# A decoder layer on one core: the first token tile rounded ahead of the weights, the expert's weights scaled in one go, its roundings and row maxima in each other's places

## What was changed

At the launch ACT rounds tile 0's tokens ahead of weights 0 and 1. In tile 8 POOL scales all four row blocks of the expert's weights behind its rotations. On ACT, `qT_out(g + 1)` goes ahead of `deviation` at a batch's end. On DVE, the row maxima of the expert's first layer move behind `mask_state(g, 1)` of tiles 8 and 9, where its roundings were, and its roundings, with the clamps, move to the heads of tiles 9 and 10, ahead of `mask_state(g, 1)`. No instruction is added or taken away.

```diff
--- before.py
+++ after.py
@@ -491,8 +491,6 @@
 
             for g in range(TILES):
                 jobs = {where: j for j, where in JOBS.get(g, [])}
-                if g == 8:
-                    scale_weights(0, (0, 1))
                 if g == 13:
                     scale_weights(1, (0, 1))
                 if has_next(g):
@@ -501,7 +499,7 @@
                 if 0 in jobs:
                     split_up(jobs[0], 0)
                 if g == 8:
-                    scale_weights(0, (2, 3))
+                    scale_weights(0, range(TT))
                 if g == 13:
                     scale_weights(1, (2, 3))
                 residual(g)
@@ -646,9 +644,9 @@
                 act.wait_ge(var_ready, PRIMED + b + 1)
                 act.activation(rstd[:, 1, :], rstd[:, 0, :], ACT.Sqrt).then_inc(std_ready, 1)
 
+            x_hi(0)
             weight_hi(0)
             weight_hi(1)
-            x_hi(0)
             x_hi(1)
             qk_out(0, PQ)
             weight_hi(2)
@@ -713,10 +711,10 @@
                 if g == TILES - 1:
                     expert_deviation()
                     expert_normalise()
+                if more:
+                    qT_out(g + 1)
                 if ends_batch(g):
                     deviation(batch_of(g))
-                if more:
-                    qT_out(g + 1)
                 if has_next(g, 2):
                     qk_out(g + 2, PQ)
 
@@ -962,10 +960,12 @@
                     channel_top(0, 0)
                 if g == 7:
                     channel_ratio(0)
-                if g == 8:
-                    row_scale(0, 0)
                 if g == 9:
-                    row_scale(0, 1)
+                    round_rows(0, 0)
+                    clamp(0, 0)
+                if g == 10:
+                    round_rows(0, 1)
+                    clamp(0, 1)
                 if g == 11:
                     linear_out(0, (2, 3))
                 if g == 12:
@@ -980,9 +980,9 @@
                 if g == 7:
                     channel_scale(0)
                 if g == 8:
-                    round_rows(0, 0)
+                    row_scale(0, 0)
                 if g == 9:
-                    round_rows(0, 1)
+                    row_scale(0, 1)
                 if g == 11:
                     channel_top(1, 1)
                 if g == 12:
@@ -1003,10 +1003,6 @@
                 attT_lo(g)
                 if g == 6:
                     channel_top(0, 1)
-                if g == 8:
-                    clamp(0, 0)
-                if g == 9:
-                    clamp(0, 1)
                 if g == 11:
                     activated()
                     channel_top(1, 0)
```

## What the kernel has to compute

```python
q, k, v, g = (heads(x @ W.T + b) for W, b in ...)       # x: 4 x 512 tokens, 512 channels
q, k = elu(rope(q)) + 1, elu(rope(k)) + 1
# per chunk of 64 tokens: S += k^T v; Z += sum k; out = sigmoid(g) * (q S) / (q Z)
x = layernorm(x + out @ Wo.T + bo)

def smooth_quant_linear(x, w):                          # of the expert: w is 512 x 512, then 512 x 256
    s = sqrt(max|x| by channel / max|w| by channel)
    xs, ws = x / s, w * s
    x_scale, w_scale = max|xs| by row / 127, max|ws| by row / 127
    x_q, w_q = clip(round(xs / x_scale)), clip(round(ws / w_scale))
    return x_q @ w_q.T * x_scale * w_scale.T
```

## Where the time went without the edit

| | us |
|---|---|
| three runs | 1130.33, 1132.45, 1132.54 (median 1132.45) |
| profiled execution, its own time | 1128.95 |
| its span in the trace | 1127.1 |
| PE busy | 1030.8 (91% of the span) |
| DVE busy | 717.8 (64%) |
| ACT busy | 402.7 (36%) |
| POOL busy | 295.3 (26%) |

### Profiler output for the unedited kernel

How to read it: one execution, slowest core, us unless ns; L and a number is a source line. 1 busy time by engine, 2 the same in 40 slices (tenths; PEclk the granted TensorE clock), 3 DMA queues, 4 the chain that set the end, 5 groups by cost and what they waited for, 6 DMA issues and landing times.

```text
span 1127.1 us, 13755 instructions
## 1 busy us (share of the span) xinstructions
PE 1030.8 (91%) x4920; PEld 809.6 (72%) x4920; DVE 717.8 (64%) x1150; ACT 402.7 (36%) x623; POOL 295.3 (26%) x245
## 2 busy tenths in 40 slices
PE   3799999989999827999999899999999999999997
PEld 2577777767777625777768687777777877888885
DVE  4565786785576646957657867764976774554542
ACT  3234333323342233344443253434253434322231
POOL 2247674543224400201222200142110132200021
PEclk9899999999999968999999999999999999999999
DMA  7116664130021025243463152446143327134421
GB/s 261 62 61 232 214 232 146 61 104 10 10 92 31 1 78 225 99 161 111 163 219 123 39 210 103 170 158 233 39 158 134 133 79 276 57 140 154 172 66 56
DMA packets 47862, 142.98 MB, mean 127 GB/s; under 512 B 3497, under 2 KB 14633, under 8 KB 42161
## 3 DMA queue, kind: packets, MB, share of 16 engines
q1 hardware_dynamic: 28720, 118.71, 28.8%
q10 hardware_dynamic: 19072, 23.35, 6.4%
HBM read 114.66 MB, written 27.39 MB: 126 GB/s over the span
## 4 chain that ended last, share of the span: by engine, by line
PE 44%; DVE 13%; issue 3%; ACT 2%; POOL 1%; DMA 1%; DVEq 0%; ACTq 0%
PE f_h L106 7%; PE f_h L107 7%; PE f_h L108 7%; PE f_h L2172 4%; PE f_y L106 3%; PE f_y L107 3%; PE f_y L108 3%; DVE f_q_mem L1933 2%; DVE f_work L1913 1%; PE f_y L2362 1%; DVE f_work L1905 1%; PE f_z_sum L106 1%; PE f_z_sum L108 1%; PE f_z_sum L107 1%; PE f_z_second L107 1%
## 5 line engine op out<-in xcount | busy, mean ns | idle before, releaser
L106 PE MATMUL f_h<-f_xT_hi,f_up 128*128 128x512 f32 x352 | 140.5, 399 | 1.6 <-issue 0.9
L107 PE MATMUL f_h<-f_xT_hi,f_up 128*128 128x512 f32 x352 | 138.4, 393 | 0.0
L108 PE MATMUL f_h<-f_xT_lo,f_up 128*128 128x512 f32 x352 | 137.7, 391 | 0.0
L106 PE MATMUL ring<-w_hi,xT_hi 128*128 128x512 f32 x256 | 110.4, 431 | 24.4 <-POOL xT_lo L429 21.8
L1505 POOL TENSOR_TENSOR f_down_lo<-f_down_raw,f_down_hi 128x512 fp32r<-128x512 f32 x44 | 61.1, 1390 | 227.5 <-ACT f_down_hi L1555 227.5
L1710 ACT ACTIVATE f_work<-f_h 128x512 f32<-128x512 f32 x88 | 52.4, 596 | 171.4 <-PE f_h L2172 114.8
L1905 DVE TENSOR_TENSOR f_work<-f_work,f_weightT 128x512 f32<-128x512 f32 x88 | 65.1, 739 | 73.7 <-ACT f_work L1710 69.9
L1516 POOL TENSOR_TENSOR weights<-weights,f_rows 128x512 f32<-128x512 f32 (+1 forms) x24 | 31.9, 1360 | 299.9 <-ACT f_rows L1637 183.6
L1913 DVE TENSOR_TENSOR f_work<-f_h,f_work 128x512 f32<-128x512 f32 x88 | 60.8, 691 | 70.8 <-PE f_h L108 65.3
L107 PE MATMUL ring<-w_hi,xT_lo 128*128 128x512 f32 x256 | 103.7, 405 | 0.0
L108 PE MATMUL ring<-w_lo,xT_hi 128*128 128x512 f32 x256 | 103.5, 404 | 0.0
(11 more groups left out here) (306 smaller groups left out, 2244.0 us busy)
## 6 DMA issues: line engine op xcount, KB each, us to landing
f_up<-up_scratch SPq DMA_DIRECT2D x44, 1408.0 KB, 6.2
f_down_raw<-in_down_stream ACTq DMA_DIRECT2D x44, 256.0 KB, 3.6
f_x<-x_scratch SPq DMA_DIRECT2D x7, 1024.0 KB, 8.8
scaled_w<-in_up_stream SPq DMA_DIRECT2D x6, 704.0 KB, 5.4
up_scratch<-q_mem SPq DMA_DIRECT2D x6, 704.0 KB, 3.6
up_scratch<-scaled_w SPq DMA_DIRECT2D x6, 704.0 KB, 3.1
x_tok<-in_x SPq DMA_DIRECT2D x4, 1024.0 KB, 5.6
out<-f_x SPq DMA_DIRECT2D x8, 512.0 KB, 3.1
```

The source lines that it names most:

```text
L106: pe.matmul(out, lhs_hi, rhs_hi, start=start, stop=False)
L107: pe.matmul(out, lhs_lo, rhs_hi, start=False, stop=False)
L108: return pe.matmul(out, lhs_hi, rhs_lo, start=False, stop=stop)
```

## Timing with the edit

Faster: a run takes 0.68% less time than it did.

Seven runs of the changed kernel lay between 1120.94 and 1127.99 us, with a median of 1123.56, against 1132.45 before: the ratio is 0.9932, with a 95% interval of 0.9912 to 0.9953. The forecast was 1124.2, in a range of 1120.0 to 1129.0. The profiled execution took 1123.56 us, 5.4 less than the profiled one before (1128.95), whereas the medians are 8.9 apart; why that is so is the last thing the experiments settle, and only in part.

The account below looks back on a forecast made before the run. PE was busy over nine tenths of the span, so only its waits and low clock could give. Launch 5.1 + tile 8 3.0 + rest 0.1 = 8.2 us off 1132.45 gave 1124.2 us, range 1120.0 to 1129.0.

Parts of the forecast that it names:

- Launch, 5.1 us: First phase's start: tokens rounded earlier let PE start at 13.4 instead of 18.54, gaining 5.1 us.
- the bound of 1.26: Launch: DVE's bias preparation beside POOL's subtraction makes DVE late by 0 to 1.26 us; 0.9 taken.
- What is late next: After PE's earlier start: third weight's load has 2 us to spare; DVE's idle time stays as long but comes earlier.
- Tile 8, 4.9 of waits and clock less 1.9 of new waits: Tile 8: waits of 0.33, 0.87, 2.14 and 1.55 of low clock go, 1.9 of new waits come; gain 3.0 us.
- The rule that tile 3's three instructions are covered and the fourth is not: POOL's scalings beside tile 9: PE's work covers three as in tile 3; new waits 0.44 + 1.45 = 1.9 us.
- Blocking at full length: Rival, POOL and DVE fully block: tile 8 alone, 1128.1 us, chance 0.12; tiles 8 to 10, 1135.6, chance 0.04.
- Roundings at the heads of tiles 9 and 10: Roundings and clamp there need 3.45 us ahead of the mask, covered by 4.4 in tile 9, 5.17 in tile 10.
- the sum of 8.2: Whole kernel: total gain of 8.2 us, from launch 5.1, tile 8 3.0 and the rest 0.1.
- the 1.55 us of tile 8's low stretch: Tile 8: PE's lower clock after its 2.14 us wait cost 1.55 us and would go with that wait.

Follow-up runs that it names:

- the run with PE at 11.78: Changed kernel with DVE's subtractions for the first weight ahead of its bias preparation; median 1125.11 us, the changed kernel beside it 1125.16.
- the swap alone: Kernel before with only DVE's row maxima and roundings of the expert's first layer exchanged in place; median 1127.99 us, ratio 0.9965.
- the slowest execution that was recorded: Changed kernel with the launch as before, profiled in the slowest of its twelve runs; 1134.79 us, 6.4 above its median.

## Afterwards

### Why the prediction was right, and where not

*Launch, 5.1 us.* Measured 5.14 at the first `feat`, 5 in the time. That they agree is luck: two errors made up for each other. PE starts at 14.30, not 13.4: DVE's bias preparation waits for its load until 10.03 instead of 9.65, and its first cast takes 1.62 us instead of 0.43 beside POOL's subtraction, so DVE is 1.56 late, past the bound of 1.26 that I had set on POOL's company alone. And PE's products reach their faster pace 3.0 us after its start instead of 4.9, so seven run slow instead of eleven, and the first projection takes 4.21 us instead of 5.10. The start 4.24 earlier and the 0.89 make the 5.13 by which DVE's third subtractions move (25.22 - 20.09), and the first `feat` hangs on those. More could hardly be had, as the run with PE at 11.78 shows, where `feat` comes 0.06 us earlier.

*What is late next.* No load was waited for after 18 us, as the forecast has it. But DVE's idle time ahead of the third `w_lo` was to stay as long as it was and only come earlier, and that failed: of its 6.55 us 1.59 are left. It isn't a thing that moves along, it is the slack that the change uses up, and DVE is the next bound.

*Tile 8, 4.9 of waits and clock less 1.9 of new waits.* Measured 3.05 for 3.0. The parts are borne out: the swap alone gives 4.14, and with `qT_out` and the launch's part, POOL's scalings still in halves, 4.79 for my 4.9, with a mask's wait of 0.18 instead of 0.33 and none of 0.43 for `xT_lo` (which of the two parts does that wasn't tried); POOL's move costs 1.74 for my 1.9. The rule that tile 3's three instructions are covered and the fourth is not was about right: DVE's five slowed instructions, at 228.14 to 234.58, sum to 7.58 us, and PE lost 1.74.

*Blocking at full length*, 0.12 and 0.04, didn't come. DVE's instructions do wait for whole POOL instructions: 1.16, 1.66 and 1.40 us for what takes 0.68, 0.69 and 0.43 without, and the first two end 0.54 and 0.55 us behind the POOL instruction that they lie beside. The Trainium skill, "SBUF — State Buffer", "Who interferes with whom", has this, and also that an instruction with at most one SBUF input, outside the two-port modes, does not contend; the trace agrees, as `att_lo`, with one input in PSUM, took 0.68 us in the midst of the scalings. What the rule doesn't give is the price, since PE had its gate and output products to do meanwhile.

*Roundings at the heads of tiles 9 and 10.* Covered, with room: in tile 9 they took 1.67 us instead of the 2.23 I used, and DVE idled 2.33 behind them. The 2.23 of the earlier trace rows weren't taken alone, as I read them: POOL's rotation, 252.26 to 253.57, lay beside the first of the four, which took 1.04 of them. So company had cost the 4.95 us of the earlier trace rows 3.28, not 2.72. And I had nothing for what leaves the sums of tile 10: with the weights' roundings and clamp out of tile 9, the waits at the start of tile 10 went, for most of 1.0 us that the sum of 8.2 doesn't have. That the medians are 8.9 apart is therefore a nearer hit than the terms deserve.

*The clock.* I credited the 1.55 us of tile 8's low stretch as gone. It went; in the profiled execution two others came. It wasn't sure to be there either, as the 2.12 us without one shows. I had no term for a stretch that falls, in some executions, on a wait that doesn't change, and it is as large as the smaller terms of the sum. Medians of several runs average it; a comparison of two single profiles, 5.4 us here against 8.9, doesn't.

### What to carry to other kernels

Before costing a start that comes earlier, follow the engine behind it to its next idle time: the gain at the end of a stretch is bounded by the slack of its busiest engine, not by the lead of the one that starts. When work of one engine is moved beside another's chain, as POOL's scalings were, try the parts of a change one by one: here the whole was 1.74 us slower in the traces than the same without that part, and 1.0 to 3.0 by the medians of two sets each, whose intervals overlap. And a wait of 1.5 us on PE cost twice that in some executions, so taking it away can gain more than its length.

### What the runs showed of the hardware

Unexpected was that a PE wait of one length (1.54 us at the same instruction, 189.44 and 189.50) is followed by the lower clock level in one execution and not in another of the same kernel, at 1.5 us each time: in 5 of 11 recorded executions behind that wait, in 16 of 40 cases with those of 1.42, 1.82 and over 2 us. What sets the choice was not tried. Over the changed kernel's sixteen runs (1120.94 to 1130.54) the mean granted clock falls, on the whole, from 0.977 to 0.969 as the time rises, so the clock has a part in the spread; the slowest execution that was recorded shows longer waits for loads as well.
